# ViT tower on eight cores: the last pair's maximum products run once instead of three times

## The diff under test

The function that says how often a step's products are repeated now returns 0 for every step. Its only user is the loop around the four products. The order of steps, the banks, the semaphores and their values stay.

```diff
@@ -208,7 +208,7 @@
 def again(step):
 
     p, x, what, n = step
-    return 2 if (p, what) == (3, "max") else 0
+    return 0
 
 
 def in_turn(step):
```

## The program it belongs to

```python
h = tok(x)                                   # patches @ W + b, class token, pos_embed
h = h + attn(ln(h), relu(1 + qk + qk*qk/2))  # first attention, "a"
z = ln(h)
nl, ns = ln(z[:32], ...), ln(z[32:], ...)
a_large = softmax_attention(nl)              # second attention, "b"
a_small = sum(g[i] * softmax_attention(ns, keep_heads=12 // (i+1), keep_ch=192 // (i+1)) for i in range(3))
z = z + concat(a_large, a_small)
nl2, ns2 = ln(z[:32], ...), ln(z[32:], ...)
z = z + concat(mlp(nl2), sum(g[i] * mlp(ns2, keep_ch=192 // (i+1)) for i in range(3)))
h = h + z
```

## The kernel as it stood

| | us |
|---|---|
| time, two runs | 308.59 and 309.99, median 309.29 |
| the profiled execution: its own time | 309.61 |
| its slowest core, first to last instruction | 307.6 |
| its other cores | 303.4 to 306.1 |
| busy on the slowest core: TensorE / VectorE / ScalarE / GpSimd | 280.0 / 206.6 / 167.0 / 73.6 |
| mean granted TensorE clock, slowest core | 0.967 (all cores 0.963 to 0.982) |

### One profiled run, no edit

How to read it: one execution, slowest core, us unless ns; L and a number is a source line. 1 busy time by engine, 2 the same in 40 slices (tenths; PEclk the granted TensorE clock), 3 DMA queues, 4 the chain that set the end, 5 groups by cost and what they waited for, 6 DMA issues and landing times.

```text
span 307.6 us, 7238 instructions; the slowest of 8 cores (303.4 to 307.6 us)
## 1 busy us (share of the span) xinstructions
PE 280.0 (91%) x2826; PEld 213.2 (69%) x2826; DVE 206.6 (67%) x503; ACT 167.0 (54%) x274; POOL 73.6 (24%) x54
## 2 busy tenths in 40 slices
PE   6797999989878999999999899999698899979995
PEld 5695968958557778678778655576487674568563
DVE  5177538774898666898885469987659977265502
ACT  1003194176505896606789936458984158956430
POOL 9002120086000390050392000005910001404100
PEclk9799999977969999999999999999979999999999
DMA  6776782701833805810307740000008100010202
GB/s 138 248 185 196 175 246 45 195 3 25 203 114 92 213 20 138 225 63 2 100 3 181 194 103 2 0 5 2 17 16 223 50 2 2 2 26 2 66 22 59
DMA packets 12654, 27.70 MB, mean 90 GB/s; under 512 B 3259, under 2 KB 6990, under 8 KB 12622
## 3 DMA queue, kind: packets, MB, share of 16 engines
q1 hardware_dynamic: 12622, 27.25, 33.8%
HBM read 10.63 MB, written 1.21 MB: 39 GB/s over the span
## 4 chain that ended last, share of the span: by engine, by line
PE 49%; DVE 18%; SPq 9%; ACT 8%; DMA 7%; issue 6%; POOL 1%; ACTq 0%; DVEq 0%; POOLq 0%
PE psum L630 38%; SPq L742 8%; PE psum L809 6%; DVE neg_max L1120 5%; DMA k_st_b<-qk_hi_b 4%; ACT probs L935 3%; PE psum L787 3%; DMA img<-in_x 2%; PE psum L846 2%; DVE xn L1070 2%; ACT x_mlp L904 1%; DVE xn L1137 1%; DVE xT L1081 1%; DMA k_st_a<-qk_hi_a 1%; POOL rstd_b L978 1%
## 5 line engine op out<-in xcount | busy, mean ns | idle before, releaser
L935 ACT ACTIVATE probs<-psum 99x792 f32<-99x792 f32 x96 | 75.5, 836 | 18.5 <-PE psum L630 18.4
L978 POOL TENSOR_TENSOR rstd_b<-ve_b,neg_half 99x8 f32<-99x8 f32 (+1 forms) x8 | 10.8, 1346 | 165.4 <-DVE ve_b L1062 165.4
L1120 DVE TENSOR_REDUCE neg_max<-psum 99x4 f32<-99x788 f32 x48 | 44.4, 973 | 7.6 <-PE psum L630 7.4
L961 ACT ACTIVATE hid<-psum,bias_fc 128x396 f32<-128x396 f32 x48 | 27.4, 593 | 22.0 <-PE psum L809 21.9
L630 PE MATMUL psum<-w_tok,img 128*99 128x192 f32 x192 | 35.6, 340 | 3.4 <-DMA img<-in_x 3.3
L630 PEld LDWEIGHTS psum<-w_tok,img 128*99 128x99 f32 x192 | 31.7, 173 | 5.7 <-DMA img<-in_x 4.7
L809 PE MATMUL psum<-x_mlp,w_fc 128*128 128x396 f32 x132 | 31.9, 366 | 0.6 <-ACT hid L961 0.3
L907 ACT ACTIVATE xT<-psum 128x396 fp32r<-128x396 f32 (+1 forms) x24 | 11.0, 497 | 37.9 <-PE psum L787 37.9
L630 PE MATMUL psum<-k_st_b,q_st_b 63*99 63x198 f32 x288 | 22.2, 279 | 6.6 <-DMA k_st_b<-qk_hi_b 5.2
L630 PEld LDWEIGHTS psum<-k_st_b,q_st_b 63*99 63x99 f32 x288 | 16.5, 170 | 14.7 <-issue 9.7
L630 PE MATMUL psum<-hid,w_fc 128*32 128x396 f32 x288 | 25.6, 499 | 0.0
(11 more groups left out here) (121 smaller groups left out, 480.6 us busy)
## 6 DMA issues: line engine op xcount, KB each, us to landing
img<-in_x SPq DMA_DIRECT2D x14, 297.0 KB, 5.4
q_st_a<-qk_hi_a SPq DMA_DIRECT2D x16, 148.5 KB, 3.0
k_st_a<-qk_hi_a SPq DMA_DIRECT2D x16, 148.5 KB, 3.1
q_st_b<-qk_hi_b SPq DMA_DIRECT2D x16, 148.5 KB, 2.9
k_st_b<-qk_hi_b SPq DMA_DIRECT2D x16, 148.5 KB, 3.1
hid<-in_w_fc SPq DMA_DIRECT2D x3, 768.0 KB, 6.5
q_st_a<-qk_lo_a SPq DMA_DIRECT2D x8, 148.5 KB, 3.1
k_st_a<-qk_lo_a SPq DMA_DIRECT2D x8, 148.5 KB, 3.0
```

Source lines behind the costliest of these rows:

```text
L935: nc.scalar.activation(probs[:, 2 * (w % 2) + n % 2, :, :], psum[0:T, 2 * t:2 * t + 2, 0:TP], func, bias=bias)\
L961: nc.scalar.activation(hid[:, hid_slot(p, m, level), :], psum[:, place(t), 0:TP], ACT.Gelu, bias=bias_fc1[:, m:m + 1]).then_inc(sem[f"bank ...
L978: nc.gpsimd.tensor_tensor(rstd[k][:, first:2, :], ve[k][:, first:2, :], neg_half[:, 4 * first:8].rearrange("p (a b) -> p a b", b=4), ALU.p ...
L1120: nc.vector.tensor_reduce(dst, src, AX.X, ALU.max, negate=True).then_inc(sem[f"bank_read{t}"], 1)
```

## Expected

It took the DMA wait until 240.49 us, then VectorE's reductions, as the bound. It mixed 1.2 us off with a clock fall costing about what is saved: 0.6 us off, 308.7 us, between 307.3 and 310.8.

## On the chip

The kernel needs nearly the same time, 0.42% more.

| | before | after |
|---|---|---|
| time, us | 309.65 median of 42 runs | 310.73 median of 43 runs |
| ratio to the kernel before (95% interval) | 1 | 1.0042 (1.0026 to 1.0059) |
| the profiled execution, its own time / slowest core's span | 309.61 / 307.6 | 312.21 / 310.2 |
| TensorE busy on the slowest core | 280.0 | 279.1 |
| TensorE instructions there (matmuls) | 2826 | 2730 |

The kernel became slower by 0.42%, 1.3 us of 309.65. The ratio leaves out executions in which one die ran clearly slower than the other. 96 matmuls of 2826 are gone, and TensorE is nevertheless busy for almost as long: its products take longer.

The account below looks back on a forecast made before the run.

Parts of the forecast that it names:

- What bounds the stretch: Last pair's maximum steps: step 5 waits for a DMA until 240.49 us, so time saved in steps 0 to 4 cannot be used.
- The gain of single steps: Steps 5 to 11, second-layer products and step 11: end near 247.2 instead of 248.42 us, 1.2 us off, 0.4%.
- its own terms: Second-layer products start at 244.8 us and take about 2.1; step 11 then takes 0.4 instead of 0.8 us.
- The odds of a fall of the clock: TensorE about as idle from 236 to 240.4 us as around 84 us: a fall given a bit more than even odds.
- The stretch near 84 us: Sign in the kernel before: TensorE busy 1.30 of 3 us, the next 3 us at a granted clock of 0.50.
- The cost of a fall: Near 241 us, over products waiting for VectorE and the first half of the second-layer products: costs about what is saved.
- The way to a slower kernel: Fall a few microseconds later doubles all second-layer products (2.20 us) and slows some first-layer products: 310.8 us; no separate chance given.
- the likeliest case: Clock fall near 241 us, at the DMA wait, given a bit more than even odds; costs about what is saved.

## Afterwards

### Why the prediction was wrong

The main cause: the repeated products kept TensorE's clock up, and without them it fell. With the maximum products of the last pair run once, TensorE was busy for 1.51 of the 5 us around the DMA wait on the slowest core (3.75 before), and the granted clock went to 0.50, 1.2 GHz, on all eight cores, where it had been 1.00 on all eight. It stayed there for 6.8 us on two cores and 10.2 us on six. The 24 second-layer MLP products that follow took 4.17 us instead of 2.20 on that core, and all that comes later hangs on them. From step 5, which waits for the DMA, to the row of maxima the kernel took 10.50 us in the mean of the cores, before 9.15, and the kernel as a whole became slower by 0.42%, 1.3 us.

The Trainium skill, "TensorE: Matmul & The Clock Gate", section "What's actually happening", says that a block sets this clock by how busy the engine has been recently, with half rate as the default that activity lifts. The trace agrees: the same products at the same place run at 0.50 or 1.00 depending on the work put ahead of them.

Point by point:

- *What bounds the stretch.* It was said that a DMA holds the sixth step (number 5), so that time saved ahead of it cannot be used. This held: the step began 4.69 us after the first product before and 4.78 after. That all behind the row of maxima hangs on it held too: from there to the end it is 58.1 us in the mean in both kernels.
- *The gain of single steps.* The forecast counted 1.2 us: a reduction that starts 0.37 us sooner, second-layer products that start after four reductions, and a last step that is shorter (its own terms, 244.8 plus 2.1 plus 0.4, end at 247.3 and not at 247.2, which makes 1.1 us). The mechanism was right, the size too large. A kernel that ran the products once only in steps 5, 8 and 11, the three that something waits for, and three times over in the other nine kept the clock at 1.00 on every core; there the stretch shrank from 9.15 to 8.26 us, 0.9 us, and the kernel was faster by 0.36% (ratio 0.9964, 0.9932 to 0.9996). Part of what is missing: VectorE still has reductions of the first five steps to finish when the DMA lands early. In that kernel, on a core where only 3.48 us lay between the first reduction and step 5, the second-layer products started 4.64 us behind step 5 and the stretch was 8.41 us; where 4.38 us did, they started after 4.41 us and it was 8.18. The forecast had 4.3.
- *The odds of a fall of the clock.* It was given a bit more than even odds and then mixed half and half with no fall. It happened on eight cores of eight, and since the time is that of the slowest core, one fallen core could have been enough. The evidence was in the trace of the kernel before, and stronger than the forecast took it. The stretch near 84 us, with 1.30 of 3 us busy, is the first pair's own run of maximum steps, each made once and with a wait for a DMA among them (1.33 us on the slowest core), and there the clock fell on all eight cores. The maximum steps of the second and third pair, also made once but spread over 16 and 21 us among other work (the first pair's: 9 us), did not bring a fall.
- *The cost of a fall.* This is the step that gave the wrong sign: a fall was said to cost about what is saved, and by that even a certain fall would have left the time where it was. It cost 10.50 less 8.26, 2.2 us, against 0.9 us saved; the difference of the two is the 1.35 us by which the stretch grew. What was mis-sized is how long the half level lasts. It began about where the forecast had it, between 2.8 us ahead of step 5's start and 0.2 us behind it, but the forecast let it cover only the first half of the second-layer products. It lasted 6.8 to 10.2 us, and on four of the eight cores these products ran at half speed from end to end (4.17 to 4.19 us instead of 2.20). Here too the first pair had shown it: its fall lasted 6.8 us on all eight cores, with TensorE busy without a break in its second half, as the windows of the slowest core before have it:

```profile
87.00:90.00 3.00, 2.76 (x26) 0.50 0.13 53
90.00:93.00 3.00, 3.00 (x20) 0.50 0.00 0
```

- *The way to a slower kernel.* The forecast named one as its rival, 310.8 us, close to the 310.73 measured. It reached that time by a fall a few microseconds later that covers all second-layer products. The fall came no later than in the likeliest case and covered them by lasting longer, so that the two times agree is in part luck.

Two other explanations are out. Single steps are not slow by themselves: in a kernel that repeated the products only in steps 0 to 4, the one core whose clock held took 8.44 us and the seven whose clock fell 9.58 to 10.65. And the repeats behind the wait do not bring the time back: with repeats only in steps 5 to 11 the clock fell on all cores, the stretch took 10.60 to 12.76 us, and the kernel was slower by 0.53% (ratio 1.0015 to 1.0091).

The kernel with repeats only ahead of the wait also taught what the forecast had not considered: a fall does not need a long wait. There TensorE waited 0.4 to 1.0 us for the DMA, then had only gaps of a few tenths of a microsecond between single steps, each waiting for VectorE to free a pair of banks, and the clock fell on seven cores. The Trainium skill, same page, section "A second HAM failure mode: psum-queue depth-cycling", tells of a kernel in which TensorE idles briefly and often between groups of products as it cycles through PSUM banks, and its clock goes back and forth between the two levels. The trace agrees as far as the fall goes: one such core was busy for 2.77 of 3 us by the profile and went to 0.50 all the same.

What stays open: a fourth kernel, which put 12 additional first-layer products ahead of the wait, ran 0.56% slower. The clock fell behind the wait on six of its cores, but it also lost 1.9 us much later, about half of it where SyncE issued four copies (in 3.47 us on one core, 2.37 on the same core before) and the other half where it issued the last stores. No run shows why.

### What to carry to other kernels

Before removing TensorE work that looks redundant, look up the granted clock and the busy time around it. If the kernel's own trace shows another stretch that is as idle as this one would become, and its clock fell, take the fall as the likeliest case and price it with the products that follow, at double their length, for as long as the half level lasted in that other stretch (6.8 us here). Then ask which of the removed products anything waits for: take out only those and leave the rest as ballast (here 0.9 us shorter, where removing all was 1.35 us longer in the same stretch).

### What the runs showed of the hardware that was not expected

- A fallen clock did not come back as soon as TensorE was busy again. On the slowest core of the changed kernel it was busy for 7.58 of 8 us from 241 us on and stayed at 0.50 throughout. With each step's products tripled behind the wait, and single ahead of it, the clock fell on all cores as well, but it was back at 1.00 3.5 to 5.0 us behind step 5's start on seven of them (changed kernel: 6.9 to 10.1 us on all), and the second-layer products took 2.20 us on all eight.
- Busy time in the profile is a poor guide to the fall: 2.77 of 3 us were busy where one fall began, and 3.75 of 5 us before did not bring one. Where TensorE makes one maximum step by itself, the weight loads of its four products take 0.25 us together, and the products show as 0.43 us busy.
